# One attention layer on one core: projecting and rotating the second batch row among the heads

**Profile.** How to read it: one execution, slowest core, us unless ns; L and a number is a source line. 1 busy time by engine, 2 the same in 40 slices (tenths; PEclk the granted TensorE clock), 3 DMA queues, 4 the chain that set the end, 5 groups by cost and what they waited for, 6 DMA issues and landing times.

```text
span 552.1 us, 8851 instructions
## 1 busy us (share of the span) xinstructions
PE 526.4 (95%) x2860; PEld 203.0 (37%) x2860; DVE 469.1 (85%) x843; ACT 395.8 (72%) x712; POOL 207.1 (38%) x406
## 2 busy tenths in 40 slices
PE   8975999999999999999999999999999999999994
PEld 3333622322333223332223332332333345566653
DVE  4998999998989989899898998989884358899976
ACT  6434546878788787887888878888778766565562
POOL 0666701233543335433354243440062112444333
PEclk9997999999999999999999999999999999999998
DMA  8968623402023020230202303120410017676673
GB/s 278 363 166 226 170 42 99 120 9 64 13 57 67 8 64 21 48 69 9 63 24 45 69 7 63 28 43 11 105 29 7 11 25 124 136 141 128 124 141 90
DMA packets 64942, 45.68 MB, mean 83 GB/s; under 512 B 44800, under 2 KB 58496, under 8 KB 64896
## 3 DMA queue, kind: packets, MB, share of 16 engines
q1 hardware_dynamic: 64896, 45.11, 35.3%
HBM read 24.45 MB, written 8.52 MB: 60 GB/s over the span
## 4 chain that ended last, share of the span: by engine, by line
PE 79%; DVE 12%; issue 3%; DMA 2%; ACT 1%; POOL 1%; SPq 0%; DVEq 0%; POOLq 0%; ACTq 0%
PE psum L552 23%; PE psum L538 22%; PE psum L523 20%; PE psum L639 5%; PE psum L509 2%; PE psum L622 2%; DMA probs<-probs 2%; DVE mx L889 2%; DVE resid L869 2%; PE psum L499 2%; DVE probs L1012 2%; DVE stage L1004 1%; PE psum L600 1%; DVE probs L869 1%; PE psum L490 1%
## 5 line engine op out<-in xcount | busy, mean ns | idle before, releaser
L889 DVE TENSOR_REDUCE mx<-psum 128x1 f32<-128x512 f32 x512 | 320.2, 683 | 36.1 <-PE psum L523 34.2
L820 ACT ACTIVATE probs<-psum 128x512 f32<-128x512 f32 x512 | 273.8, 596 | 74.7 <-PE psum L538 73.3
L523 PE MATMUL psum<-stage 96*128 96x512 bf16 x512 | 192.2, 382 | 7.3 <-DVE mx L889 3.5
L538 PE MATMUL psum<-stage 99*128 99x512 bf16 x512 | 192.4, 382 | 1.6 <-ACT probs L820 1.6
L552 PE MATMUL psum<-probs,vst 128*32 128x512 f32 x1024 | 140.5, 605 | 0.0
L538 PEld LDWEIGHTS psum<-stage 99*128 99x128 bf16 x512 | 49.4, 97 | 149.5 <-ACT probs L820 94.3
L523 PEld LDWEIGHTS psum<-stage 96*128 96x128 bf16 x512 | 49.6, 98 | 70.8 <-DVE mx L889 38.7
L639 PE MATMUL psum<-wT,stage 128*128 128x512 bf16 x256 | 58.2, 379 | 0.0
L1161 POOL TENSOR_TENSOR tq<-tsign 128x512 bf16<-128x512 bf16 x12 | 13.9, 1156 | 73.3 <-ACT tsign L830 73.3
L1124 POOL CAST negm<-nm 128x8 bf16<-128x8 f32 x32 | 6.1, 191 | 83.7 <-DVE nm L905 83.7
L552 PEld LDWEIGHTS psum<-probs,vst 128*32 128x32 f32 x1024 | 20.7, 108 | 45.4 <-ACT probs L820 33.9
(11 more groups left out here) (89 smaller groups left out, 506.0 us busy)
## 6 DMA issues: line engine op xcount, KB each, us to landing
stage<-qk_parts SPq DMA_DIRECT2D x32, 192.0 KB, 3.8
stage<-qk_parts SPq DMA_DIRECT2D x32, 128.0 KB, 4.1
qk_parts<-part SPq DMA_DIRECT2D x8, 384.0 KB, 4.9
qk_parts<-wT SPq DMA_DIRECT2D x8, 384.0 KB, 4.7
early<-x_t SPq DMA_DIRECT2D x4, 512.0 KB, 8.2
attn<-w_gu SPq DMA_DIRECT2D x1, 2048.0 KB, 14.1
stage<-qk_parts SPq DMA_DIRECT2D x32, 64.0 KB, 4.1
resid<-x SPq DMA_DIRECT2D x2, 1024.0 KB, 6.8
```

Source lines behind the costliest of these rows:

```text
L523: pe.matmul(scores[turn_of(m)], qst[0:KROWS, kk, h, t * P:(t + 1) * P], kst[0:KROWS, kk, h, half * CH:(half + 1) * CH], start=True, stop=T ...
L538: pe.matmul(scoresT[bank_of(i, m)], kst[0:KROWS + MROWS, kk, h, key * P:(key + 1) * P], qst[0:KROWS + MROWS, kk, h, c * CH:(c + 1) * CH], ...
L820: act.activation(probs[:, m % 8, :], scoresT[bank_of(i, m)], ACT.Exp, scale=SCALE).then_inc(exp_done, 1)
L889: dve.tensor_reduce(mx[:, h, c // 2, c % 2:c % 2 + 1], scores[turn_of(m)], AX_X, ALU.max).then_inc(sc_used, 1)
```

**Timings so far.**

| | before |
|---|---|
| median of 3 runs | 553.6 us |
| profiled execution, its own time | 553.93 us |
| its span | 552.1 us |
| TensorE matmuls busy | 526.4 us (95%) |
| VectorE busy | 469.1 us (85%) |
| ScalarE busy | 395.8 us (72%) |
| GpSimd busy | 207.1 us (38%) |
| chain that ended last, by engine | PE 79%, DVE 12%, issue 3%, DMA 2% |

**Task.**

```python
# B, S, D = 2, 1024, 256; 16 heads of 16
q, k, v = x @ Wq + bq, x @ Wk + bk, x @ Wv + bv      # float32
q, k = rope(q), rope(k)                              # even and odd columns rotated per position
p = softmax(q @ k.T / 4)                             # per batch row and head
x = layernorm(x + (p @ v) @ Wo + bo)
g, u = split(x @ ternary(w_gate_up).T)               # ternary: per group of 64 weights, rounded to -s, 0, s
h = silu(g) * u
x = layernorm(x + rms_norm(h) @ ternary(w_proj).T)
```

**Modification.**

- The pairs are ordered by batch row: blocks 0, 2, 1, 3 instead of 0, 1, 2, 3.
- Only chunks 0 to 3 (batch row 0) are projected and rotated in the prologue, as before, with three rotation buffers; the last chunk's parts are cut in halves, the low part by VectorE.
- Chunks 4 to 7 (two units each, j = 4 to 11), v (units 0 to 3 and 12 to 15) and the folded bias (unit 16) are projected in units, each of which ScalarE evacuates. Units 0 to 8 stand in the prologue, 9 to 12 among the first 24 maxima tiles, 13 to 16 in step 0.
- GpSimd rotates chunks 4 to 7 and makes two of their parts; ScalarE makes the other two. Chunks 4 and 5 are rotated by GpSimd ahead of step 0, 6 and 7 in steps 1 and 2; they are stored later.
- The bias of v is no longer added to v; it is multiplied by Wo once and added to the output bias.
- The rounding of the feed-forward weights runs in steps 3 to 14 instead of 1 to 12; its first input's load stays ahead of the stores, its second input's load goes behind the stacks of three pairs. The k half of the first stack is issued on ScalarE's queue.

```diff
 FIRST_STEP = 8
-AHEAD = 3
 WARM = 2
-EARLY_V = 6
 HALF = ST // 2
 BY_DMA = NT - 1
 MROWS = 3
-LOOP_STEPS = 12
-assert LOOP_STEPS == NTCH and LOOP_STEPS % BUFS == 0
+TERN_STEP = 3
+assert TERN_STEP + NTCH < PAIRS
+BLOCKS = (0, 2, 1, 3)
+NOW = PROJ // B
+UNIT_SLOTS = {-27: 9, -21: 10, -17: 11, -10: 12}
+LATE_UNITS = {0: 13, 3: 14, 4: 15, 7: 16}
...
             load_xT(3)
             sp.dma_start(eyef[:], eye).then_inc(ld_eye, 16)
-            sp.dma_start(wv[:], w_v.rearrange("(k p) n -> p k n", p=P)).then_inc(ld_v, 16)
-            sp.dma_start(bv[:], b_v.broadcast_to([P, D])).then_inc(ld_v, 16)
+            sp.dma_start(bvs[:], b_v).then_inc(ld_bias, 16)
+            sp.dma_start(bo[:], b_o.broadcast_to([P, D])).then_inc(ld_bias, 16)
+            sp.dma_start(wo[:], w_o.rearrange("(k p) n -> p k n", p=P)).then_inc(ld_wo, 16)
             sp.dma_start(wraw_gu.rearrange("p (r n) -> p r n", n=D),
                          w_gu.rearrange("(r p) n -> p r n", p=P)).then_inc(ld_tern, 16)
-            sp.dma_start(wraw_p.rearrange("p (r n) -> p r n", n=F),
-                         w_p.rearrange("(r p) n -> p r n", p=P)).then_inc(ld_tern, 16)
-            sp.dma_start(bo[:], b_o.broadcast_to([P, D])).then_inc(ld_res, 16)
-            sp.dma_start(wo[:], w_o.rearrange("(k p) n -> p k n", p=P)).then_inc(ld_wo, 16)
...
-            for n in range(4):
+            for n in range(NOW):
                 store_parts(n)
             for m in range(4):
-                sp.wait_ge(stored[m], 32)
-            load_stack(0, 0)
-            for n in range(4, 8):
-                store_parts(n)
-                if n == 4:
-                    load_stack(1, 0)
-            for m in range(4):
-                sp.wait_ge(stored[m], 64)
-            load_stack(2, 0)
+                sp.wait_ge(stored[m], 16)
+            load_stack(0, BLOCKS[0], (0,))
+            load_stack(1, BLOCKS[0])
+            load_stack(2, BLOCKS[0])
+            sp.dma_start(wraw_p.rearrange("p (r n) -> p r n", n=F),
+                         w_p.rearrange("(r p) n -> p r n", p=P)).then_inc(ld_tern, 16)
+            load_stack(3, BLOCKS[0])
             move_rows(0, 0, 0)
-            load_stack(3, 0)
+            store_parts(4)
...
+                if 1 <= i <= 3:
+                    store_parts(i + 4)
...
+            def early_unit(j):
+                ge(pe, unit_used, j - 1 if j < 14 else j)
+                if j > 12:
+                    pe.wait_ge(rows_copied, {13: 1, 14: 2, 15: 2, 16: 3}[j])
+                out_bank = unit_bank(j)
+                if j < 4 or 12 <= j < 16:
+                    project_v(j if j < 4 else j - 8, out_bank).then_inc(unit, 1)
+                elif j == 16:
+                    pe.wait_ge(ld_wo, 16)
+                    pe.wait_ge(bvx_ready, 1)
+                    for kt in range(KT):
+                        mm = pe.matmul(out_bank[:, 0:D], bvx[:, kt, :], wo[:, kt, :], start=(kt == 0), stop=(kt == KT - 1))
+                    mm.then_inc(unit, 1)
+                else:
+                    project_qk(NOW + (j - 4) // 2, (j - 4) % 2, out_bank).then_inc(unit, 1)
...
+                if n < 4:
+                    pe.wait_ge(unit_used, (12, 14, 16, 17)[n])
...
-            pe.wait_ge(ld_v, 32)
-            pe.wait_ge(proj_used, PROJ - 1)
-            for t in range(4):
-                project_v(t)
+            project_now(0)
+            project_now(1)
+            early_unit(0)
+            project_now(2)
+            early_unit(1)
+            project_now(3)
+            for j in range(2, 9):
+                early_unit(j)
+            pe.wait_ge(proj_used, NOW)
             for m in range(-TILES, -FIRST_STEP):
                 max_scores(0, 0, m, lambda d: 0)
-                since = m + TILES - AHEAD
-                if since == -1:
-                    for t in range(4, EARLY_V):
-                        project_v(t)
-                if since > 0 and since % 2 == 1 and EARLY_V + since // 2 < NT:
-                    project_v(EARLY_V + since // 2)
+                if m in UNIT_SLOTS:
+                    early_unit(UNIT_SLOTS[m])
                 if m == -TILES // 2 + 3:
                     pe.wait_ge(consts, 3)
-                    pe.wait_ge(proj_used, PROJ)
                     turn_negm(0, 0)
-            pe.wait_ge(v_copied, PROJ)
             pe.wait_ge(ones, 2)
...
+                    if i == 0 and s in LATE_UNITS:
+                        early_unit(LATE_UNITS[s])
...
-            for n in range(PROJ + 1):
-                if n == PROJ:
-                    copy_v(1)
-                if n > 0:
-                    act.wait_ge(rest, n)
-                    act.wait_ge(rest_odd, n)
-                    act.activation(two(part[(n - 1) % 4][:, MID[0]]), two(rot[(n - 1) % 4][:, 1]), ACT.Copy).then_inc(mid, 1)
-                if n == PROJ - 1:
-                    copy_v(0)
-                if n < PROJ:
-                    act.wait_ge(rotated_even, n + 1)
-                    act.wait_ge(rotated_odd, n + 1)
-                    ge(act, stored[n % 4], 32 * (n // 4))
-                    act.activation(two(part[n % 4][:, HIGH[n % 2]]), two(rot[n % 4][:, 0]), ACT.Copy).then_inc(high, 1)
...
+            act.wait_ge(ld_b, 16)
+            for n in range(NOW - 1):
+                high_part(n)
+                mid_part(n)
+                for j in ((), (0,), (1, 2))[n]:
+                    evacuate(j)
+            evacuate(3)
+            for e in range(2):
+                act.wait_ge((rotated_even, rotated_odd)[e], NOW)
+                act.activation(part[3][:, HIGH[1], e], rot_of(3)[:, 0, e], ACT.Copy).then_inc(high, 1)
+            evacuate(4)
+            for e in range(2):
+                act.wait_ge(rest, NOW + e)
+                act.activation(part[3][:, MID[0], e], rot_of(3)[:, 1, e], ACT.Copy).then_inc(mid, 1)
+            evacuate(5)
+            for m in range(4):
+                act.wait_ge(stored[m], 16)
+            for first, _, part_k, count in RUNS:
+                act.dma_start(kst[HD * first:HD * (first + count), 0],
+                              scratch[1, BLOCKS[0], part_k:part_k + count].rearrange("r (d h) t -> (r d) h t", h=BH)
+                              [:, 0:2, :]).then_inc(staged[0], 16)
+            for j in range(6, 13):
+                if j == 12:
                     copy_rows(0, 0)
-                copy_v(n)
-                cast_weights(n - 2)
-
+                evacuate(j)
+                if j == 7:
+                    for e in range(2):
+                        high_late(4, e)
+                if j in (8, 9, 10):
+                    cast_weights(j - 8)
+                if j == 11:
+                    for e in range(2):
+                        mid_late(4, e)
+                if j == 12:
+                    cast_weights(3)
...
+                    if i == 0 and s in LATE_UNITS:
+                        evacuate(LATE_UNITS[s])
+                    if i <= 2 and s in (4, 5):
+                        high_late(5 + i, s - 4)
+                    if i <= 2 and s in (6, 7):
+                        mid_late(5 + i, s - 6)
+                    if i in (1, 2) and s == 2:
+                        cast_weights(3 + i)
+                    if s in (3, 6) and ternary(i):
+                        n, q = (s - 3) // 3, i - TERN_STEP + 1
+                        act.wait_ge(tdiffs, 2 * q - 1 + n)
+                        act.wait_ge(tsteps, 4 * q)
...
+            def last_remainders():
+                r = rot_of(NOW - 1)
+                dve.wait_ge(rotated_odd, NOW)
+                for e in range(2):
+                    dve.wait_ge(high, NOW + e)
+                    dve.tensor_tensor(r[:, 1, e], r[:, 0, e], part[NOW - 1][:, HIGH[1], e], ALU.subtract).then_inc(rest, 1)
+                for e in range(2):
+                    dve.wait_ge(mid, NOW + e)
+                    dve.tensor_tensor(part[NOW - 1][:, LOW[1], e], r[:, 1, e], part[NOW - 1][:, MID[0], e], ALU.subtract
+                                      ).then_inc(low_last, 1)
...
+            for n in range(NOW):
+                r, a, half = rot_of(n), n % 2, n // 2 % 2
                 cols = slice(half * CH, (half + 1) * CH)
                 dve.wait_ge(ld_tab[half], 16)
-                ge(dve, low, n - 3)
+                ge(dve, low, n - 2)
...
-            reduce(0, 0, 0, 3)
-            less_high(PROJ - 1)
-            reduce(0, 0, 3, 2 * ST)
+            reduce(0, 0, 0, 2 * ST)
...
+            def late_term(n, e):
+                pool.wait_ge(unit_used, 4 + 2 * (n - NOW) + e + 1)
+                if n == NOW:
+                    pool.wait_ge(low_last, 2)
+                ge(pool, low, n - 1)
+                cols = slice(n // 2 % 2 * CH, (n // 2 % 2 + 1) * CH)
+                x = raw[:, n - NOW, e].rearrange("p (o t) -> p o t", o=1).to_broadcast([P, 2, CH])
+                pool.tensor_tensor(rot_of(n)[:, e], x, tab[:, :, cols], ALU.mult).then_inc(late_terms, 1)
+            def late_rotate(n):
```

(119 more changed lines are left out.)

113 lines of the change are left out of this document (57 added, 56 removed).

**Forecast.** The prediction took VectorE to bound the kernel ahead of the first pair of heads, and TensorE from about 83 us. Its terms, -8 + 2 + 1, made -5 us: 548.5 us, 543 to 554 us with 8 chances in 10.

**After the run.** The kernel needs nearly the same time, 0.35% more.

| | before | after |
|---|---|---|
| median | 554.01 us (13 runs) | 556.47 us (13 runs) |
| ratio after to before | | 1.0035, 95% interval 1.0024 to 1.0047 |
| profiled execution, its own time | 553.93 us | 558.02 us |
| its span | 552.1 us | 556.2 us |
| VectorE busy | 469.1 us | 448.2 us |

The kernel became slower by 0.35%, 2 to 2.5 us. The profiled execution of after is one of the slower ones, 1.5 us above its median; so of the 4.1 us between the two spans some 1.5 us belong to that execution and not to the change. Where it matters, the profiles of other kernels that are equal up to some point are set beside it.

A forecast was written before the change was run, and what follows sets the result against it.

The forecast's parts named there:

- VectorE loses about 20 us of rotation: Ahead of the first pair of heads: VectorE no longer rotates chunks 4 to 7, about 20 us before the first row maximum.
- The first maximum comes at 44 us, 4.7 us earlier, as two queues save 2 us of issuing: End of the prologue: the first row maximum, at 48.69 us before, waits for the first stack and comes at about 44 us.
- The 24 tiles take 24 x 0.65 = 15.6 us and end near 60 us: First 24 maxima tiles: with only four units among them they end near 60 us instead of 68 us, a gain of 8 us.
- Units 13 to 16 (three of v and the bias, in step 0) are 6.5 us of TensorE, of which 2 us show: Step 0: these units add up to 6.5 us of TensorE work; part hides in waits, so 2 us are given back.
- The second weights' load may hold the move of the maxima by 1 us: SyncE's queue: this load now stands ahead of the move of the first maxima and may delay it by 1 us.
- The late rotation has room on GpSimd, ScalarE's additions cost nothing: Steps 0 to 2: GpSimd has room for late rotation in 2.1 us operations; ScalarE's added work costs nothing visible.
- The forecast's way to a slower kernel: Steps 0 to 2: the load holding SyncE's queue and late parts stop TensorE over 8 us together; 557 us; slower by over 0.5%: 0.09.

**Why the prediction was wrong.**

It forecast 548.5 us, 543 to 554 us, and 0.72 for faster; the kernel took 556.47 us against 554.01 us and is slower by 0.35%. The main cause is where TensorE's projections stand and how long each piece is. Eight of them (seven of 1.7 to 1.9 us, one of 0.9 us) stand among the first 24 tiles of row maxima and in step 0. Each makes VectorE wait for scores or lengthens a chain that the two engines share, and this took back what VectorE's freed time had given. With the matmuls of the four units of step 0 left out the kernel took 552.59 us, 3.9 us less (ratio to before 0.9965); with those of the four units among the tiles left out 554.47 us, 2.3 us less by the ratios to before (0.9993 against 1.0035).

- *VectorE loses about 20 us of rotation.* Right: it was busy 20.9 us less, and stood idle for 11.42 us until the first scores.
- *The first maximum comes at 44 us, 4.7 us earlier, as two queues save 2 us of issuing.* It came at 45.88 us, 2.8 us earlier; the saving is the part that failed. The loads of the first stack began 1.0 us earlier than before (38.22 against 39.24 us), but with two queues the first scores came 7.2 us after that, and 6.6 us before the change, with one. With the whole stack issued by one engine again the kernel's first scores came at 44.90 us, 6.6 us after the first issue, with two at 45.37 us; with the second and third stack held back they came after 6.6 us too. ScalarE issued its half in 1.3 us, where one queue had taken 4.1 us for both, and the stack landed no sooner. The Trainium skill, "DMA: Bandwidth & Descriptors", section "Issuing engines are not separate DMA queues", says that DMAs begun by several engines share the same 16 DMA engines, and that only the sequencer's time to start them is saved; the traces agree.
- *The 24 tiles take 24 x 0.65 = 15.6 us and end near 60 us.* This is the step that failed most, 4 us. They took 19.6 us and ended at 65.5 us. The sum took VectorE's 0.65 us a tile and took four units for few enough to cost nothing. The 0.65 us came from a stretch of the kernel before in which TensorE did one piece of v of 0.86 us behind every two scores and VectorE never stood idle; TensorE, at 1.3 us for two tiles, was what set it. The units of the change are 1.72 us each, twice as long. VectorE has three score banks to go on with, and each unit left a gap: 2.78, 0.63, 0.42 and 0.64 us. Without the units' matmuls the tiles took 14.9 us. So fewer matmuls than before (8.6 us on the chain instead of 12.2 us) cost as much. No run here splits the units into such halves; that this would hide them is only argued from the kernel before. The first of the four took 3.62 us instead of 1.88 us: TensorE had been idle for 3.04 us, and its granted clock from 48.4 to 52.2 us was 0.50, the lower of the two levels, 1.2 GHz. The Trainium skill, "TensorE: Matmul & The Clock Gate", section "What's actually happening", names these two levels, 1.2 GHz after idleness and 2.4 GHz when busy; the trace agrees, with 3.62 us against 1.88 us for the same matmuls. This part is not new: before, the first two pieces of v among the tiles took 3.62 us as well, behind waits of 3.00 and 2.96 us.
- *Units 13 to 16 (three of v and the bias, in step 0) are 6.5 us of TensorE, of which 2 us show.* The 6.5 us were nearly right (6.1 us on the chain), the 2 us not: the stretch took 32.7 us instead of 28.4 us, and 28.3 us without the matmuls. VectorE busy 14.13 us and TensorE 14.14 of 15 us was read as two engines with waits to fill; but the two take turns on one chain, on which VectorE's maxima held 9.3 us before and still 3.3 us after. Of the 6.1 us of units only some 1.8 us were hidden.
- *The second weights' load may hold the move of the maxima by 1 us.* It did not: it took 0.42 us to issue at 45.5 us, while before the change, at 9.12 us, it had taken 7.32 us.
- *The late rotation has room on GpSimd, ScalarE's additions cost nothing.* Right for step 0 (28.3 us with both in place, without the units' matmuls). In steps 1 and 2 0.4 us were lost; no run leaves out the late parts there, so their share stays open.
- Missed altogether: the rounding ends two steps later. The copies of outputs slip by 0.44 us in step 13 and by 0.48 and 0.46 us in the next two. The 0.46 us at the head of the last step is TensorE waiting for GpSimd's last rounding: with the rounding a step earlier this slip was gone. That the 0.44 us in step 13 come from the reciprocals and the magnitudes both on VectorE there is only argued; it appears in each kernel that rounds in step 13, the one that differs from before in nothing else included. The 0.48 us in step 14 is not the change's for certain: in the five other kernels that round in step 14 this slip was 0.27, 0.22, 0.06 us and twice nothing.

The forecast's way to a slower kernel, 557 us through a blocked queue and late parts that stop TensorE, names nearly the measured time, but not what happened: the queue was free, and the late parts cost 0.4 us at most up to step 2.

The sum as measured in the profiles of before and after: -2.5 us to the 24th tile (forecast -8), +4.3 us in step 0 (forecast +2), +0.4 and +1.4 us in later steps (forecast 0), nothing for the queue (forecast +1), and +0.6 us behind the heads; 4.1 us in all, of which the medians keep 2 to 2.5 us. The rest is what executions of one kernel differ by: the first output copy stood 1.4 us apart in two kernels equal to before up to there, and 1.4 us apart in two equal to after, and the part behind the heads took 103.4 to 104.3 us in kernels that are equal there. With the means of these kernels (the 24th tile at 68.7 us before, 64.9 us after) the first term is -3.8 us, and the first four terms make 2.3 us, as the medians say.

Where part of the gain lies one more run shows. It moved two of the units into TensorE's idle time ahead of the first scores, put the stack back on one queue and took ScalarE's wait for the stores away. It took 555.08 us, 1.5 us less than the change as made by the ratios to before, and can't be told from before.

**What to carry to other kernels.**

When work is taken off the engine that a stretch waits for, price the stretch again for the engine that comes second, with the idle time that its own operations leave to the first: an operation longer than the buffers between the two bridge makes a gap each time, however much slack the busy shares show. A pace read from a stretch with pieces of 0.86 us does not hold for pieces of 1.72 us, even where there are fewer of them; so where the work can be cut into smaller pieces, look at that first (this case argues it from the kernel before and did not run it). Work that must be done by some point belongs in time in which its engine is idle for want of data; look for what keeps it from there (here ScalarE's copies out of PSUM, which stood behind a wait for stores). And where a change shifts a background task to later steps, look at who waits for its last part, and at what else those steps hold on the same engine.

**What the runs showed of the hardware.**

- The issue of one 1 MB load took 7.32 us of SyncE's queue when it followed 2 MB of another load and the inputs, and 0.42 us when issued at 45.5 us behind 15 loads of stacks.
- Where TensorE had less to do among the tiles its granted clock fell further: 0.50 from 50 to 60 us with the units' matmuls left out, 0.71 with two of them moved away, 0.88 in after. VectorE's pace of 0.61 us a tile did not suffer, but the next unit did (3.05 and 2.89 us). With the four units left out, the stretch from the 24th tile to the first output copy took 34.2 us instead of 32.7 us: here part of what was saved among the tiles was paid back behind them.
- In the kernel with the rounding a step earlier TensorE waited 3.37 us behind the late chunk and the rounding, and its granted clock was 0.52 in the 5.3 us behind the wait.
- A unit on q or k is two float32 matmuls of 512 columns, recorded as four, and took 1.72 us on the chain. The Trainium skill, "FP8 and Floating Point Precision", section "TensorE Precision Notes", gives four passes for float32, and "TensorE: Matmul & The Clock Gate", section "Wait — 56ns, not 53.3ns?", 215.7 ns from start to start at 512 columns; an estimate from these two pages is 2 x 4 x 0.2157 = 1.73 us. The trace agrees, with 1.72 us.
